# Side work of GpSimd moved out of the fronts of a four-layer cross-attention and expert kernel, with functions loaded ahead on ScalarE

## Chip, cores and metric

One Trainium2 chip, one of its cores. The metric is the device time of one execution in microseconds (us), as the median of several.

## What is computed

x has 4 batches of 512 tokens of 128 features (2048 tokens, 16 tiles of 128). There is a context of 77 tokens of 96 features per batch. Four layers follow one another, each of them

```
x = x + cross_attention_l(layernorm(x), context)
x = x + ffn_l(layernorm(x))
```

The attentions have 16 heads of 64, 8 of 128, 16 of 64 (with a null key and value, a mask of the context, and a layernorm of its output) and 16 of 8. The FFNs are mixtures of 8 experts of which each token takes two. In layer 0 all experts are computed for all tokens and weighted (SiLU). In layer 1 tokens are sent to slots (512 for each expert, exact GELU), with a shared expert for tokens that found no slot. In layer 2 all experts are computed and masked (SiLU), and each expert's output is scaled by a mean weight. In layer 3 tokens are gathered into slots (640 each, SiLU).

## The kernel before, in words

Each engine has a program of its own, written out by hand in order; semaphores join them. Every engine goes through the layers in the same stages:

- **attention(l)**: for each of 16 tiles, TensorE turns the tile, multiplies it with G (keys with the query weights folded in; 616 or 624 columns for 8 heads), VectorE takes the maximum and subtracts it, ScalarE takes Exp, VectorE sums and inverts, GpSimd multiplies (L1310), TensorE turns the probabilities (L610, L615) and multiplies them with VW (values with the output weights folded in, L630). ScalarE starts with two normalised tiles XN (`x_norm`, L1028) as soon as VectorE has the shift (L1507).
- **front(l)**: the layernorm of x for the FFN. VectorE computes variances, GpSimd the powers (`powers`, L1242, L1244), VectorE the rows RW, one instruction for each tile (L1518): 12 tiles first, the last 4 after the last tile of the attention (semaphore `f_xn`). TensorE turns four tiles at a time (L694), ScalarE copies the result to XTA (L1097, L1095), and TensorE computes the router's logits (L685, `gates`).
- **router(l)**: some 30 to 50 dependent small instructions on VectorE (top-2 of 8, places in the slots), with an Exp on ScalarE (L1103 to L1109) and sums on TensorE (L706, L707; L717; L723).
- **prep(l + 1)**: the keys and values of the next layer. TensorE multiplies keys for each chunk (L490), then one product for each head (L518), then the values (L522). The callback `between()` puts the router's TensorE part among the head products, after a quarter of them (layer 3's prep has no head products and calls it at its end). ScalarE evicts them (L985, L986, L989, L963). GpSimd's part, `prep` at L1246, clears VB (L1250, 3296 columns), and in layer 2 writes the null key (L1254), adds OFF to the keys to shut masked ones (L1258, 2464 columns, semaphore `keys_shut`) and writes the null values (L1264); in layer 1 it scales two weights FB (L1271); in layer 3 it makes BM4 and multiplies the keys into G (L1282). `blocks3` (L1294) writes layer 3's VB.
- **experts**: layer 0 `experts0`: GpSimd splits tokens into two float32r halves (L1333 to L1336), three products each on TensorE (L742 to L744), SiLU on ScalarE (L1118). Layer 1: GpSimd copies RW (L1404) and issues 32 indirect DMA writes of rows to slots in DRAM (L1411); SyncE loads the slots (XS) once all have landed; TensorE turns them (L872) and runs the experts (L897, L898, L908). While the writes go on, TensorE does the rest of prep and then the shared expert (`fallback`, L801, L802, L794), VectorE the `residual` (L1787). Layer 2 `experts2`: GpSimd splits the tokens, HI2 the high half (L1362, a copy) and XAL the low half (L1364, a subtraction); TensorE L827 to L832 and L843 in a loop of two rounds, ScalarE SiLU (L1154). `scale_down` (L1370) scales the down weights once the router is done. Layer 3: gathers (L1379).

The order on GpSimd after attention(l) is: `powers(2l + 1, 1)`, in layer 2 the split of tokens, `prep(l + 1)`, then the layer's expert work. On TensorE it is attention, front, prep(l + 1) with the router inside, experts, `project_values(l + 1)`.
## Time and profile before

| | us |
|---|---|
| median of 3 runs | 1014.75 (1014.53 to 1021.38) |
| the profiled execution | 1017.43 |
| its span, first to last instruction | 1015.5 |
| TensorE busy in the span | 824.3 (81%) |
| VectorE busy | 588.1 (58%) |
| ScalarE busy | 443.1 (44%) |
| GpSimd busy | 389.1 (38%) |
| mean granted TensorE clock | 0.894 of full |

PE is TensorE's matmuls, DVE VectorE, ACT ScalarE, POOL GpSimd. Times in rows are microseconds from the start of the span. In a row of the timeline the first number is the start, the second the busy time of the instructions merged in it, xN their count, and the bracket the idle time of the engine before them with what ended it.

### The profile page before, as it was taken

To read this page: it belongs to the slowest core of one execution; us is meant where nothing else is said; L and a number is where in the kernel's file an instruction comes from. 1 tells how busy PE (TensorE), PEld (TensorE's weight loads), DVE (VectorE), ACT (ScalarE), POOL (GpSimd) and SP (SyncE) were. 2 spreads that over 40 slices of the span, in tenths; PEclk is the share of its full clock that TensorE was granted. 3 is DMA by queue.
4 is the path that set the end of the run, shared out by engine and by line. 5 is a ranking of instruction groups with operands and counts; after the bars stand their busy time and mean duration, and the time that the engine had idled before them with its cause. 6 is when DMAs were issued, how large, how long until landed. Compare 5 with 4: busy or idle time off the path is not lost.

```text
span 1015.5 us, 16572 instructions
## 1 busy us (share of the span) xinstructions
PE 824.3 (81%) x5138; PEld 672.1 (66%) x5142; DVE 588.1 (58%) x1482; ACT 443.1 (44%) x1053; POOL 389.1 (38%) x385
## 2 busy tenths in 40 slices
PE   5989998899978967469939887579979985199991
PEld 2668876899966754236717666457757765199991
DVE  3158885354517966212269999633458985555544
ACT  3665553666635534223625453122346651044430
POOL 1324443111112374726624444510324441367751
PEclk9799997999999985879969999789959997599996
DMA  8520000000003000124320000000020004121114
GB/s 297 178 83 1 0 1 1 1 0 0 1 10 147 1 1 21 45 67 151 98 93 2 0 0 1 0 1 1 0 94 1 1 2 135 21 32 32 46 38 136
DMA packets 32281, 44.12 MB, mean 43 GB/s; under 512 B 3826, under 2 KB 24596, under 8 KB 31458
## 3 DMA queue, kind: packets, MB, share of 16 engines
q1 hardware_dynamic: 27618, 35.38, 10.9%
q0 software_dynamic: 4608, 8.02, 3.2%
q8 instruction: 32, 0.52, 0.2%
q14 instruction: 23, 0.19, 0.1%
HBM read 29.61 MB, written 15.25 MB: 44 GB/s over the span
## 4 chain that ended last, share of the span: by engine, by line
PE 54%; issue 16%; DVE 13%; POOL 7%; ACT 5%; DMA 2%; another core or an unknown queue 1%; DVEq 0%; SPq 0%; POOLq 0%; ACTq 0%
PE PS L630 7%; PE PS L908 5%; PE PS L552 4%; PE PS L601 4%; PE PS L764 3%; PE PS L610 3%; POOL slots L1411 2%; PE PS L518 2%; POOL PR L1310 2%; PE PS L891 2%; PE PS L892 2%; PE PS L893 2%; PE PS L743 2%; PE PS L744 2%; PE PS L742 2%
## 5 line engine op out<-in xcount | busy, mean ns | idle before, releaser
L1310 POOL TENSOR_TENSOR PR<-PR,RI 128x616 f32<-128x616 f32 (+1 forms) x112 | 136.8, 1221 | 245.8 <-DVE RI L1566 245.8
L630 PE MATMUL PS<-VW,PT 128*128 128x128 f32 (+5 forms) x1120 | 155.6, 287 | 26.4 <-DVE ST L1522 16.7
L630 PEld LDWEIGHTS PS<-VW,PT 128*128 128x128 f32 (+2 forms) x1120 | 137.8, 196 | 48.6 <-issue 18.9
L1538 DVE TENSOR_REDUCE MX<-PS 128x8 f32<-128x616 f32 (+1 forms) x112 | 88.9, 794 | 72.3 <-PE PS L601 59.9
L1045 ACT ACTIVATE PT<-PS 128x512 f32<-128x512 f32 x112 | 66.7, 596 | 144.4 <-PE PS L615 144.4
L601 PE MATMUL PS<-G,XTB 128*128 (+3 forms) x320 | 100.9, 440 | 3.2 <-DVE PR L1549 3.0
L1899 DVE TENSOR_TENSOR HS<-PS,GS 128x384 f32<-128x384 f32 (+2 forms) x80 | 42.4, 529 | 102.5 <-ACT GS L1179 102.3
L1555 DVE TENSOR_REDUCE RS<-PR 128x8 f32<-128x616 f32 (+1 forms) x112 | 88.7, 792 | 10.0 <-ACT PR L1053 6.3
L1053 ACT ACTIVATE PR<-PR 128x616 f32<-128x616 f32 (+1 forms) x112 | 80.9, 723 | 27.3 <-DVE PR L1549 20.4
L601 PEld LDWEIGHTS PS<-G,XTB 128*128 128x128 f32 x320 | 55.5, 194 | 44.0 <-issue 41.8
L1801 DVE SCALAR_TENSOR_TENSOR HS<-PS,W,GS 128x128 f32<-128x128 f32 x144 | 41.6, 345 | 56.8 <-ACT GS L1118 56.8
L1179 ACT ACTIVATE GS<-PS 128x384 f32<-128x384 f32 (+2 forms) x80 | 37.5, 469 | 79.2 <-PE PS L893 53.5
L610 PE MATMUL PS<-CN,PR 128*128 128x128 f32 x448 | 69.5, 278 | 3.1 <-POOL PR L1310 3.1
L1549 DVE TENSOR_TENSOR PR<-PS,MX 128x616 f32<-128x616 f32 (+1 forms) x80 | 63.4, 793 | 0.1
L552 PE MATMUL PS<-AW,VB 128*128 128x128 f32 (+2 forms) x432 | 53.7, 279 | 5.3 <-ACT VB L999 4.1
L1379 POOL DMA_INDIRECT XS<-slots,GID x40 | 42.1, 1053 | 40.3 <-DVE SID L1699 28.4
L610 PEld LDWEIGHTS PS<-CN,PR 128*128 128x128 f32 x448 | 54.0, 144 | 4.6 <-POOL PR L1310 4.6
L1118 ACT ACTIVATE GS<-PS,S 128x128 f32<-128x128 f32 x144 | 42.2, 365 | 31.0 <-PE PS L744 24.4
L552 PEld LDWEIGHTS PS<-AW,VB 128*128 128x128 f32 (+2 forms) x432 | 49.6, 189 | 8.7 <-ACT VB L999 5.2
L1396 POOL DMA_INDIRECT made<-YS,SID x40 | 42.0, 1049 | 25.2 <-ACT YS L1190 15.4
L1242 POOL TENSOR_TENSOR SM<-SM,NH 128x16 f32<-128x16 f32 (+2 forms) x12 | 24.9, 2072 | 69.8 <-DVE SM L1495 41.0
L891 PE MATMUL PS<-H 128*128 128x256 f32 (+1 forms) x128 | 45.2, 353 | 2.6 <-DVE XSL L1891 2.6
(254 smaller groups left out, 1799.3 us busy)
## 6 DMA issues: line engine op xcount, KB each, us to landing
made<-XS SPq DMA_DIRECT2D x2, 2048.0 KB, 21.5
AW<-in_aw SPq DMA_DIRECT2D x2, 2048.0 KB, 7.6
RW<-made SPq DMA_DIRECT2D x16, 256.0 KB, 4.9
WS<-in_ew SPq DMA_DIRECT2D x8, 384.0 KB, 3.2
WK<-in_ew SPq DMA_DIRECT2D x3, 768.0 KB, 5.7
WG<-in_ew SPq DMA_DIRECT2D x3, 768.0 KB, 8.2
slots<-XS SPq DMA_DIRECT2D x1, 2064.0 KB, 14.2
XS<-slots SPq DMA_DIRECT2D x8, 258.0 KB, 3.0
```

Of the source, the lines that this page charges most:

```text
L552: op = mm(acc, lhs, AW[:, w0 + j * P:w0 + (j + 1) * P], start=(n == 0), stop=(n == len(ws) - 1 and not bias))
L601: op = mm(flat[:, a:z], lhs[:, par, :], g[:, a:z], start=True, stop=True)
L610: mm(PS[:, 4, c * P:(c + 1) * P], src[:, c * P:(c + 1) * P], ident, is_transpose=True, start=True, stop=True)
L630: op = mm(acc, PT[0:m, c, :], VW[0:m, batch_of(t), hf * 5 + c, :], start=(hf == 0 and c == 0), stop=end)
L891: mm(acc, WH3[:, k, w:w + P], XH3[:, k, cols], start=True, stop=False)
L908: op = mm(PS[:, 4 + (k * G + g) % 2, j * P:(j + 1) * P], HS[:, q, j * P:(j + 1) * P], w_down[:, (2 * H + c) * P:(2 * H + c + 1) * P], star ...
L1045: A(PT[:, 0:4, :], PS[:, 4, :].rearrange("p (c n) -> p c n", n=P), ACT.Copy).then_inc(pte_ready, 1)
L1053: A(p, p, ACT.Exp).then_inc(exp_ready, 1)
L1310: g.tensor_tensor(p, p, RI[:, q, :].unsqueeze(2).to_broadcast([P, 8, KEYS[l]]), ALU.mult).then_inc(prob_ready, 1)
L1538: v.tensor_reduce(mx, scored(q), AX.X, ALU.max).then_inc(max_ready, 1)
L1549: v.tensor_tensor(prview(l, ph * H + hf), scored(q), MX[:, q, :].unsqueeze(2).to_broadcast([P, 8, KEYS[l]]), ALU.subtract).then_inc(sub_re ...
L1555: v.tensor_reduce(RS[:, q, :], prview(l, ph * H + hf), AX.X, ALU.add).then_inc(sum_ready, 1)
```

## The change

1. GpSimd's memset of VB in layer 0's front, with what follows it, waits for all rows of that front (`f_xn`); so does the split of tokens in layer 2.
2. Layer 2's null columns, OFF addition and memset of VB go from GpSimd to VectorE, as `shut_keys`, behind layer 1's router and ahead of the residual. TensorE calls `between()` ahead of its wait for them.
3. GpSimd's prep(3) goes behind `scale_down`.
4. The high half HI2 in layer 2 is copied by ScalarE straight from PSUM, behind each XTA copy; TensorE waits for it before it uses the bank again.
5. `load_kind(func)` on ScalarE is an activation of one column of a small tile KIND, at the start of each attention (Exp) and of `experts0` and `experts2` (Silu).

```diff
@@ TensorE
                         if h == 0:
                             pe.wait_ge(p_ev, n0 + k)
                             if l == 2:
+                                between()
                                 pe.wait_ge(null_in, 1)
                                 pe.wait_ge(keys_shut, 1)
-                        if h == g // 4:
+                        if h == g // 4 and l < 2:
                             between()
...
                     if b >= 2:
                         pe.wait_ge(f_xta, B * l + b - 1)
+                        if l == 2:
+                            pe.wait_ge(x2_hi, b - 1)
...
                     pe.wait_ge(un_made, 1)
+                    pe.wait_ge(x2_hi, B)
...
-                pe.wait_ge(x2_halves, 2 * B)
+                pe.wait_ge(x2_halves, B)
@@ ScalarE
+            def load_kind(func):
+
+                A(KIND[:, 1:2], KIND[:, 0:1], func)
+
...
             def first_blocks(l):
-                act.wait_ge(vb_zero, l + 1)
                 if l == 2:
+                    act.wait_ge(vb_zero2, 1)
                     act.wait_ge(null_in, 3)
+                else:
+                    act.wait_ge(vb_zero, l + 1)
...
+                load_kind(ACT.Exp)
                 act.wait_ge(shift_ready, l + 1)
                 x_norm(0, 0)
...
                         A(dst, PS[:, 4 + b % 2, :], ACT.Copy).then_inc(f_xta, 1)
+                    if l == 2:
+                        A(HI2[:, b * S:(b + 1) * S], PS[:, 4 + b % 2, :], ACT.Copy).then_inc(x2_hi, 1)
...
+                load_kind(ACT.Silu)
                 act.wait_ge(r_done, 1)
...
                 n0, N = UP2, len(PLAN2)
+                load_kind(ACT.Silu)
                 act.wait_ge(un_turned, 1)
...
             act.wait_ge(const_in, 80)
+            act.wait_ge(kinds_made, 1)
@@ GpSimd
             def prep(l):
-                if l < 3:
+                if l < 2:
 
                     wait(pool, p_ev, PREP0[l])
+                    wait(pool, f_xn, T * l)
                     g.memset(VB[:, :, :], 0.0).then_inc(vb_zero, 1)
                     pool.wait_ge(vb_zero, l + 1)
-                if l == 2:
-                    pool.wait_ge(vb_ready, BLOCKS0[2])
...
             def split_input2():
 
+                pool.wait_ge(f_xn, T * 3)
                 for b in range(B):
                     pool.wait_ge(f_gate, B * 2 + b + 1)
+                    pool.wait_ge(x2_hi, b + 1)
                     x_b, hi = XTA[:, b * S:(b + 1) * S], HI2[:, b * S:(b + 1) * S]
-                    g.tensor_copy(hi, x_b).then_inc(x2_halves, 1)
-                    pool.wait_ge(x2_halves, 2 * b + 1)
                     g.tensor_tensor(XAL[:, b * S:(b + 1) * S], x_b, hi, ALU.subtract).then_inc(x2_halves, 1)
...
+            g.memset(KIND[:, :], 0.0).then_inc(kinds_made, 1)
...
                 if l == 2:
                     split_input2()
-                if l < 3:
-                    prep(l + 1)
                 if l == 0:
+                    prep(1)
                     experts0()
                 if l == 2:
                     scale_down()
+                    prep(3)
                     blocks3()
@@ VectorE
+            def shut_keys():
+
+                dve.wait_ge(vb_ready, BLOCKS0[2])
+                v.memset(VB[:, :, :], 0.0).then_inc(vb_zero2, 1)
+                dve.wait_ge(p_ev, PREP0[2] + CHUNKS[2])
+                v.tensor_copy(KV[:, :, B * NK:B * NK + 1], null_k.unsqueeze(1).to_broadcast([P, 8, 1])).then_inc(null_in, 1)
+                k_all = KV[:, :, 0:B * NK]
+                v.tensor_tensor(k_all, k_all, OFF[:, :, :].rearrange("p b k -> p (b k)").unsqueeze(1).to_broadcast([P, 8, B * NK]),
+                                ALU.add).then_inc(keys_shut, 1)
+                dve.wait_ge(vb_zero2, 1)
+                for hh in range(2):
+                    r = 64 * hh
+                    c = PADV + hh * KEYS[2]
+                    v.tensor_copy(VB[r:r + 64, :, c:c + 1], CN[r:r + 64, C_COL + 2:C_COL + 3].unsqueeze(1).to_broadcast([64, 8, 1])).then_inc(null_in, 1)
...
                 router(l)
                 if l == 1:
+                    shut_keys()
                     residual()
```

## Rows read from the trace of the kernel before

**Rows 1.** What TensorE waited for: us in total, times, longest us

```profile
PE PS L872 <- DMA XS<-slots: 18.7, 1, 18.7
...
PE PS L694 <- DVE RW L1518: 14.5, 4, 6.1
```

**Rows 2.** Timeline, VectorE: the last four rows in layers 0, 1, 2, 3

```profile
161.35 3.41 DVE L1518 TENSOR_SCALAR RW<-X,SM 128x128 f32<-128x128 f32 x4 [1.12 <-POOL SM L1242]
...
370.69 3.81 DVE L1518 TENSOR_SCALAR RW<-X,SM 128x128 f32<-128x128 f32 x4 [1.12 <-POOL SM L1242]
...
647.29 3.84 DVE L1518 TENSOR_SCALAR RW<-X,SM 128x128 f32<-128x128 f32 x4 [1.13 <-POOL SM L1242]
...
848.05 1.12 DVE L1518 TENSOR_SCALAR RW<-X,SM 128x128 f32<-128x128 f32 x4 [1.12 <-POOL SM L1242]
```

**Rows 3.** Timeline, GpSimd: side work in fronts 1 and 2

```profile
371.58 2.84 POOL L1250 MEMSET VB<- 128x3296 f32 x1
...
380.06 2.34 POOL L1404 COPY RW<-RW 128x512 f32<-128x512 f32 x4
...
647.90 1.26 POOL L1364 TENSOR_TENSOR XAL<-XTA,HI 128x512 fp32r<-128x512 f32 x1
...
658.60 2.82 POOL L1282 TENSOR_TENSOR G<-KV,BM 128x308 f32<-128x308 f32 x4
```

**Rows 4.** Timeline, VectorE: router instructions in layers 1 and 2

```profile
378.92 0.92 DVE L1475 TENSOR_TENSOR SM<-SM 128x16 f32<-128x16 f32 x2 [4.42 <-PE PS L685]
...
381.80 0.74 DVE L1475 TENSOR_TENSOR RT<-RT,SM 128x128 f32<-128x128 f32 x1
...
658.14 0.29 DVE L1629 SCALAR_TENSOR_TENSOR RT<-RT,CN 128x128 f32<-128x128 f32 x1
...
660.89 0.68 DVE L1629 SCALAR_TENSOR_TENSOR RT<-RT,CN 128x128 f32<-128x128 f32 x1
```

**Rows 5.** ScalarE: groups (busy, mean ns, idle before), then timeline at attentions 1, 3

```profile
L1154 ACT ACT_TABLE_LOAD x2 | 2.6, 1283 | 4.3 <-remote 4.3
...
L1118 ACT ACT_TABLE_LOAD x1 | 1.3, 1283 | 0.6 <-PE PS L744 0.6
...
L1208 ACT ACTIVATE gcol<-CN 128x1 f32<-128x1 f32 x1 | 0.2, 203 | 8.6 <-DMA AW<-in_aw 8.6
```

```profile
303.33 0.87 ACT L1028 ACTIVATE XN<-X,SM 128x128 f32<-128x128 f32 x2
...
306.92 1.28 ACT L1053 ACT_TABLE_LOAD   x1
...
737.29 0.88 ACT L1028 ACTIVATE XN<-X,SM 128x128 f32<-128x128 f32 x2 [0.58 <-DVE SM L1507]
```

```profile
306.98 0.80 DVE L1549 TENSOR_TENSOR PR<-PS,MX 128x616 f32<-128x616 f32 x1
```

**Rows 6.** VectorE's timeline; the 32 slot writes (ns minimum/median/maximum, first and last start)

```profile
889.06 0.82 DVE L1891 TENSOR_TENSOR XSL<-XTS,H 128x640 fp32r<-128x640 f32 x1
...
396.11 4.20 DVE L1787 TENSOR_SCALAR X<-X,SM 128x128 f32<-128x128 f32 x16
```

```profile
L1411 POOL DMA_INDIRECT slots<-RW,IX x32: 971/971/1222, 394.9 to 434.7; - x32
```

**Rows 7.** Timeline, TensorE: head products 5 to 16, values, end of shared expert

```profile
387.70 1.41 PE L518 MATMUL PS<-KV,AW 64*128 64x309 f32 x4
...
400.66 7.08 PE L522 MATMUL PS<-CTM,AW 96*128 96x308 f32 x16 [0.20 <-ACT G L986]
...
419.87 1.16 PE L794 MATMUL PS<-FB,HS 128*128 128x128 f32 x8 [0.52 <-DVE HS L1833]
```

**Rows 8.** Stretches: length, busy PE, PEld, DVE, ACT, POOL, clock, DMA share, GB/s

```profile
164.80:173.00 8.20, 8.19 (x28) 6.60 (x29) 3.01 (x10) 2.16 (x5) 2.60 (x8) 0.50 0.00 1
439.80:446.10 6.30, 5.52 (x10) 2.54 (x11) 0.00 (x0) 1.28 (x2) 0.00 (x0) 0.50 0.00 1
848.00:849.00 1.00, 0.19 (x2) 0.10 (x1) 0.95 (x4) 0.21 (x1) 0.01 (x1) 0.94 0.98 221
```

More of the change, by code:

```diff
@@ L181, in fused_decoder_kernel @@
         BAR = sb("BAR", [P, E, P // 2], BF16)
+        KIND = sb("KIND", [P, 2])
         PS = ctx.enter_context(nc.psum_tensor("PS", [P, 8, 512], F32))
@@ L219, in fused_decoder_kernel @@
         p_mm, p_ev, vb_ready = sem("p_mm"), sem("p_ev"), sem("vb_ready")
-        vb_zero, null_in, gk_done = sem("vb_zero"), sem("null_in"), sem("gk_done")
+        vb_zero, vb_zero2, null_in, gk_done = sem("vb_zero"), sem("vb_zero2"), sem("null_in"), sem("gk_done")
+        kinds_made = sem("kinds_made")
         keys_shut, less_ready = sem("keys_shut"), sem("less_ready")
@@ L248, in fused_decoder_kernel @@
         w3_hi, w3_split, x3_hi, x3_split = sem("w3_hi"), sem("w3_split"), sem("x3_hi"), sem("x3_split")
-        w2_halves, x2_halves = sem("w2_halves"), sem("x2_halves")
+        w2_halves, x2_hi, x2_halves = sem("w2_halves"), sem("x2_hi"), sem("x2_halves")
         up_halves, t_split = sem("up_halves"), sem("t_split")
@@ L1246, in prep @@
             def prep(l):
-                if l < 3:
+                if l < 2:
                     wait(pool, p_ev, PREP0[l])
+                    wait(pool, f_xn, T * l)
                     g.memset(VB[:, :, :], 0.0).then_inc(vb_zero, 1)
                     pool.wait_ge(vb_zero, l + 1)
-                if l == 2:
-                    pool.wait_ge(vb_ready, BLOCKS0[2])
-                    g.tensor_copy(KV[:, :, B * NK:B * NK + 1], null_k.unsqueeze(1).to_broadcast([P, 8, 1])).then_inc(null_in, 1)
-                    pool.wait_ge(mask_made, 2)
-                    pool.wait_ge(p_ev, PREP0[2] + CHUNKS[2])
-                    k_all = KV[:, :, 0:B * NK]
-                    g.tensor_tensor(k_all, k_all, OFF[:, :, :].rearrange("p b k -> p (b k)").unsqueeze(1).to_broadcast([P, 8, B * NK]),
-                                    ALU.add).then_inc(keys_shut, 1)
-                    pool.wait_ge(null_in, 1)
-                    for hh in range(2):
-                        r = 64 * hh
-                        c = PADV + hh * KEYS[2]
-                        g.tensor_copy(VB[r:r + 64, :, c:c + 1], CN[r:r + 64, C_COL + 2:C_COL + 3].unsqueeze(1).to_broadcast([64, 8, 1])).then_inc(null_in, 1)
-                        pool.wait_ge(null_in, 2 + hh)
                 if l == 1:
```

## The prediction

> **What bounds the kernel now.** I read three views in this order: what ended TensorE's idle time, then the four fronts on VectorE and GpSimd in order of time, then ScalarE's table loads. TensorE is the engine on the path in most of the span, and its long waits are few. It waits 18.7 us for the first slots of layer 1's experts and 14.5 us in four waits for the last four normalised rows of each front [rows 1]. Those four rows are four equal instructions. In layer 3 they take 1.12 us together, in layers 0, 1 and 2 they take 3.41, 3.81 and 3.84 us [rows 2]. What differs is GpSimd: in the first three layers it does side work in that very stretch, a memset of 2.84 us or copies and subtractions of up to 1.26 us [rows 3], and the rows end just behind it. So VectorE is held by GpSimd, and TensorE by VectorE. The same holds in the router: a two-input addition over 128x128 takes 0.29 us alone and 0.68 us while GpSimd multiplies G [rows 3, 4]. Last, ScalarE's table loads of 1.28 us stand right before functions that somebody waits for [rows 5].
>
> **Layer 0.** The memset of VB and the two scalings of FB now wait for all 16 rows. Rows: 3.41 - 1.12 = 2.3 us off, all on the path, since TensorE's transposes wait for the last row. The memset is only needed by ScalarE's VB blocks some 15 us later, and GpSimd's splits of the tokens come before TensorE reaches the experts. Silu loaded ahead: ScalarE sat idle 0.6 us before that load [rows 5]; the load moves into this gap, plus a one-column activation of 0.20 us (its nearest row is a one-column copy [rows 5]), so 0.6 - 0.20 = 0.4 us is gained. Before layer 0's attention no Exp load stood at all; the new one-column Exp costs 0.2 us. Layer 0: -2.5 us.
>
> **Head of layer 1's attention.** Here loading ahead hurts. ScalarE goes from the last VW copy straight into the first normalisation at 303.33, with no idle time [rows 5], so load and dummy put 1.28 + 0.20 = 1.5 us before the first XN, and all that follows waits for it. Before, the load ended at 308.20 and VectorE's subtraction at 307.78, so the load in its old place cost 0.4 us [rows 5]. That is a loss of 1.1 us at least. TensorE's gap grows by the same 1.5 us, so its clock may fall to half for the first scores; bounds 1.1 and 2.7 us (of the 3.65 us from the first normalisation to the first subtraction [rows 5], the 1.6 or so that are TensorE's would take twice as long), I take +1.9.
>
> **Front and router of layer 1.** GpSimd no longer clears VB, adds OFF or writes the null columns; it goes straight to the four copies of RW, 2.34 us together, 0.6 us each [rows 3]. Three of them don't wait for the last rows, so the fourth row can still be held by one copy: the rows end some 0.7 us later than in a clean front. 3.81 - 1.12 - 0.7 = 2.0 us off. In the router, two small additions took 0.92 us beside the OFF addition (some 0.4 alone), one wide one 0.74 instead of 0.29 [rows 4]: 1.0 us off. So slot numbers and the 32 indirect writes come 3.0 us earlier: the first at 391.9 instead of 394.9 [rows 6]. These writes, not TensorE, set when the experts start.
>
> **The work moved to VectorE.** Behind the router VectorE clears VB (3296 columns), adds OFF (2464 columns) and writes small columns. An addition over 640 columns took 0.82 us [rows 6], so 2464 at the same cost per column beyond a fixed part are 2.7 us. For VectorE's memset no row of this size exists; GpSimd's took 2.84 us [rows 3]; bounds 1.5 and 3.2, I take 3.0. With two small copies: 5.9 us. The router ended at 396.1 [rows 6], now 393.1, so the keys are shut at 399.1. On TensorE the between-call (slot sums) goes ahead of that wait, so the router isn't held; behind the wait stand 16 head products, 8 value products and the shared expert. The last 12 heads took 387.70 to 400.66, and all to the end of the shared expert 33.3 us [rows 7]; four more heads at the same 1.08 us give 37.6 us. End: 399.2 + 37.6 = 436.8. The slots came at 439.8 (end at 421.0 plus the 18.7 us wait) and come now at 436.8 plus what VectorE's new work costs the writes. The first write took 1.22 us, beside small VectorE work, the others 0.97 [rows 6]; bounds 0 and 5.7 us (both long instructions hold GpSimd), I take 0.5, because the residual's 16 instructions beside the writes show no such hold. Start at 437.3 instead of 439.8: -2.5 us. So the cover of 18.7 us is used up to within half a microsecond: from here on a later shut costs one for one.
>
> The Trainium skill, page "SBUF — State Buffer", section "Who interferes with whom", has a VectorE copy or tensor_scalar in a two-port mode lock GpSimd out for its whole length, a two-input addition only against GpSimd's reads, and a memset not at all. By that page the writes would lose nearly nothing here, and the sum would be 0.5 us lower; its lock for the rows of a front agrees with [rows 2, 3].
>
> TensorE's long idle stretch before the experts is gone: it ends its shared expert and starts turning the first slots half a microsecond later. Before, the first 6.3 us of the experts ran at half clock (0.50) with 5.5 us of busy TensorE [rows 8]; at full clock that is half, 2.8 us off. I count it: -2.8.
>
> **Layer 2.** GpSimd's split waits for the rows: 3.84 - 1.12 = 2.7 us off. The HI2 copies move to ScalarE behind each XTA copy; ScalarE is idle there, only the next batch but one waits for them, and nothing is late. The G products move behind scale_down, out of the router: three VectorE instructions slowed by 0.39 us each (one of them stands in [rows 4]), 1.2 us, of which I give back 0.4, since the last XAL subtraction (1.26 us [rows 3]) can now meet another one: -0.8. Their new place is covered until the VB blocks of layer 3 are wanted. Silu loaded ahead hides under the router, and the load inside the experts' loop, taken in each of its two rounds [rows 5], goes: 2 x 1.28; TensorE has a product of its own to do beside each, which covers a part, so between 0 and 2.6, and I take 2.2, as the gate that waits for the load is the first of its round. Layer 2: -5.7 us. Attention of layer 2: ScalarE is idle long before it, 0.
>
> **Head of layer 3's attention.** ScalarE waited 0.58 us for the shift before its first normalisation [rows 5]. 1.28 + 0.20 - 0.58 = +0.9 us; the old load there stood in idle time.
>
> **Sum.** -2.5 + 1.9 - 2.5 - 2.8 - 5.7 + 0.9 = -10.7 us. The profiled execution took 1017.43 us (span 1015.5); it would be 1006.7. Against the median of 1014.75, some 2.7 us below that one, 1004.0.
>
> **Rivals.**
> (1) No clock gain in layer 1: TensorE has small gaps here too (shared expert, then the wait for XTS), and the clock falls all the same. For it: in layer 3's clean front it had begun to fall within the microsecond in which the rows were written, 0.94 at 848 to 849 [rows 8]. Against: the gap is half a microsecond. 1004.0 + 2.8 = 1006.8.
> (2) Layer 0's clock stays up too. TensorE's gap before its last transposes shrinks by the 2.3 us; the 8.2 us after it ran at half clock [rows 8] and would take up to 4.1 us less. For it: the small gap. Against: the clean front of layer 3 has the same four rows in its gap, and its clock fell [rows 8]. 1004.0 - 3.5 = 1000.5.
> (3) VectorE's long instructions hold GpSimd's writes by their full 5.7 us, and the experts start cold: 1006.8 + 5.2 = 1012.0. For it: the write of 1.22 us [rows 6]. Against: only a quarter of a microsecond.
> (4) Slower than before: VectorE's addition over KV is held by the stream of writes, as a row of the front is by a memset, and gets through only when they end, 391.9 + 32 x 1.28 = 432.9. Then keys are shut at 435.6, TensorE ends its shared expert at 473.2 and the experts start 33.4 us later than before: 1006.8 + 2.5 + 33.4 = 1042.7. It decides from a shut later than 407, some 8 us past my 399. Against it: the 16 residual instructions beside the writes took 4.20 us, 0.26 each [rows 6].
> (5) The change doesn't do what it says: the loads inside layer 2's loop stay, and the dummies only add. The line of layer 0's experts has one single load though its body loops [rows 5], which speaks against. 1004.0 + 2.2 = 1006.2. The Trainium skill, page "ScalarE activation tables: per-element evaluation and per-set limits", section "Table sets in the compiler and the runtime", says that the loads are placed per block; by that page the loop's load would stay, as this rival has it.
>
> **How the numbers follow.** Forecast 0.38, (1) 0.28, (2) 0.16, (3) 0.09, (4) 0.03, (5) 0.06. The range 999.0 to 1011.0 holds the forecast, (1), (2), (5) and part of (3); its ends are (2) with layer 1's head at its cheap bound, and (3) with a memset at its short bound. A measurement of this kernel can tell about 1% from no change, 10.1 us, so the line is at 1004.6. Below it: (2), some two thirds of the forecast and little of (1), 0.45. Above 1024.9: (4) and a little for what I don't see, 0.04. Between: 0.51.
>
> **What would show it.** The four last rows at 1.1 us in layers 0 and 2 and about 1.8 in layer 1; no table load in the experts' loop; a load at the head of layer 1's attention with nothing idle before it; the first write at 392; TensorE's wait for the first slots under 2 us, with the clock at 1.0 behind it. Wrong it would be if a write takes far over 1 us beside VectorE's memset, if TensorE ends its shared expert well after the slots are in, or if the rows still take over 3 us.

## The result and the profile after

The changed kernel took 1005.06 us (median of 4 runs, 1001.07 to 1007.86) beside 1016.29 us for the kernel before on the same chip: a ratio of 0.9886, 95% interval 0.9855 to 0.9918. In a second series it took 1002.11 us (999.94 to 1005.14) beside 1017.26, ratio 0.9845 (0.9816 to 0.9874). So the change brings 1.1 to 1.5%. The forecast was 1004.0. The profiled execution took 1004.48 us, its span is 1002.6 (before 1015.5).

To see where 12.9 us went, I cut the span into stages that each kernel has: the first normalised tile XN of each attention, and the start of the last four rows RW of each front. The two kernels differ in each stage by what the change did and by what TensorE's clock happened to do, so the experiments below take them apart. "L1 to slots" runs from the last four rows to TensorE's first turning of XS, "L1 experts" from there to layer 2's first XN.

| stage, us | before | after | difference |
|---|---|---|---|
| start to first XN | 57.79 | 60.71 | +2.92 |
| attention 0 | 103.56 | 103.54 | 0.0 |
| layer 0: last rows to XN | 141.98 | 138.19 | -3.8 |
| attention 1 | 67.36 | 67.04 | -0.3 |
| L1 to slots | 69.07 | 66.23 | -2.8 |
| L1 experts | 83.28 | 80.57 | -2.7 |
| attention 2 | 124.25 | 124.49 | +0.2 |
| layer 2: last rows to XN | 90.00 | 85.15 | -4.85 |
| attention 3 | 110.76 | 108.58 | -2.2 |
| layer 3 | 167.45 | 168.10 | +0.65 |

**The rows.** The timeline of VectorE and of GpSimd, the changed kernel:

```profile
164.25 1.11 DVE L1524 TENSOR_SCALAR RW<-X,SM 128x128 f32<-128x128 f32 x4 [1.12 <-POOL SM L1260]
...
369.48 1.11 DVE L1524 TENSOR_SCALAR RW<-X,SM 128x128 f32<-128x128 f32 x4 [1.12 <-POOL SM L1260]
...
640.77 1.12 DVE L1524 TENSOR_SCALAR RW<-X,SM 128x128 f32<-128x128 f32 x4 [1.14 <-POOL SM L1260]
```

```profile
369.41 1.01 POOL L1262 TENSOR_TENSOR SM<-SM,NH 128x4 f32<-128x4 f32 x1
370.37 2.36 POOL L1409 COPY RW<-RW 128x512 f32<-128x512 f32 x4
```

All four fronts now write their rows in 1.1 us, where three took 3.4 to 3.8 [rows 2]. In layer 1 GpSimd's copies start at 370.37, before the rows end at 370.59, and hold nothing in these 0.2 us.

**Layer 1, the writes and the shut keys.** VectorE, then GpSimd, then TensorE:

```profile
388.11 0.18 DVE L1671 CAST IX<-RK 128x32 int32<-128x32 f32 x1
...
390.88 2.81 DVE L1792 MEMSET VB<- 128x3296 f32 x1 [0.37 <-issue]
393.61 0.11 DVE L1794 COPY KV<-CN 128x8 f32<-128x8 f32 x1
393.63 2.71 DVE L1796 TENSOR_TENSOR KV<-KV,OFF 128x2464 f32<-128x2464 f32 x1
396.26 0.36 DVE L1802 COPY VB<-CN 64x8 f32<-64x8 f32 x2
```

```profile
389.32 1.22 POOL L1416 DMA_INDIRECT slots<-RW,IX  x1 [16.60 <-issue]
390.85 0.98 POOL L1416 DMA_INDIRECT slots<-RW,IX  x1 [0.30 <-issue]
392.13 0.97 POOL L1416 DMA_INDIRECT slots<-RW,IX  x1 [0.31 <-issue]
393.41 0.97 POOL L1416 DMA_INDIRECT slots<-RW,IX  x1 [0.30 <-issue]
394.68 2.50 POOL L1416 DMA_INDIRECT slots<-RW,IX  x1 [0.30 <-issue]
397.49 0.97 POOL L1416 DMA_INDIRECT slots<-RW,IX  x1 [0.30 <-issue]
```

```profile
396.44 1.40 PE L521 MATMUL PS<-KV,AW 64*128 64x309 f32 x4 [14.23 <-DVE VB L1802]
...
435.71 0.63 PE L878 MATMUL PS<-CN,XS 128*128 128x128 f32 x4 [1.34 <-DMA XS<-slots]
```

The first write stands 19.8 us behind the start of the last rows, 24.2 before. One write took 2.50 us instead of 0.97; it began while the addition over KV ran. TensorE waits 1.34 us for the slots (18.7 before, [rows 1]), and its clock is 1.00 when it turns them.

**Table loads.** Two of the groups by line and form of ScalarE (busy, mean ns of one, then the idle time before):

```profile
L968 ACT ACT_TABLE_LOAD x5 | 6.4, 1283 | 0.1
L968 ACT ACTIVATE KIND<-KIND 128x1 f32<-128x1 f32 x6 | 1.2, 203 | 0.1
```

No load is left at the line of layer 2's experts, where two stood [rows 5]. The one at layer 1's head stands between the last VW copy and the first XN, as forecast (ScalarE's timeline):

```profile
300.75 0.27 ACT L1032 ACTIVATE VW<-PS 104x128 f32<-104x128 f32 x1
301.03 1.28 ACT L968 ACT_TABLE_LOAD   x1
302.33 0.20 ACT L968 ACTIVATE KIND<-KIND 128x1 f32<-128x1 f32 x1
302.44 0.86 ACT L1040 ACTIVATE XN<-X,SM 128x128 f32<-128x128 f32 x2
```

### The profile page after: what moved, and what is told of

Its sections match the earlier page's. It is cut to its first block, busy times and chain, and to the rows that moved or that the text cites. A ratio compares the mean times of both kernels' runs of the same rounds, so it can differ in the third digit from the quotient of the medians.

```text
span 1002.6 us, 16584 instructions
## 1 busy us (share of the span) xinstructions
PE 822.6 (82%) x5142; PEld 672.0 (67%) x5142; DVE 585.4 (58%) x1487; ACT 444.9 (44%) x1062; POOL 380.0 (38%) x377
## 4 chain that ended last, share of the span: by engine, by line
PE 56%; issue 15%; DVE 13%; POOL 7%; ACT 6%; DMA 2%; DVEq 0%; SPq 0%; POOLq 0%; ACTq 0%
PE PS L633 7%; PE PS L555 5%; PE PS L914 5%; PE PS L604 4%; PE PS L770 3%; PE PS L613 3%; POOL slots L1416 3%; POOL PR L1315 2%; PE PS L897 2%; PE PS L898 2%; PE PS L521 2%; PE PS L899 2%; PE PS L849 2%; PE PS L749 2%; PE PS L750 2%
## 5 line engine op out<-in xcount | busy, mean ns | idle before, releaser
L555 PE MATMUL PS<-AW,VB 128*128 128x128 f32 (+2 forms) x432 | 56.7, 289 | 5.3 <-ACT VB L1009 4.1
L555 PEld LDWEIGHTS PS<-AW,VB 128*128 128x128 f32 (+2 forms) x432 | 52.5, 198 | 8.8 <-ACT VB L1009 5.2
L521 PE MATMUL PS<-KV,AW 64*128 64x308 f32 (+2 forms) x80 | 33.7, 692 | 17.8 <-DVE VB L1802 14.2
```

The lines of the kernel that those rows point to most:

```text
L521: mm(PS[:, bk_, 0:n], AW[r:r + dh, 2048 + j * P:2048 + (j + 1) * P], KV[r:r + dh, j, 0:n], start=True, stop=True).then_inc(p_mm, 1)
L555: op = mm(acc, lhs, AW[:, w0 + j * P:w0 + (j + 1) * P], start=(n == 0), stop=(n == len(ws) - 1 and not bias))
```

## The experiments

Twelve kernels ran. Their stages, read from one profile each, in us:

| kernel | start | att. 0 | L0 | att. 1 | L1 to slots | L1 exp. | att. 2 | L2 | att. 3 | L3 |
|---|---|---|---|---|---|---|---|---|---|---|
| changed_again | 60.13 | 104.00 | 139.73 | 66.44 | 65.29 | 80.60 | 125.29 | 85.16 | 108.92 | 167.54 |
| rows_wait_only | 56.00 | 103.57 | 140.09 | 68.36 | 69.16 | 83.44 | 124.26 | 88.18 | 107.91 | 168.03 |
| no_silu_load | 53.96 | 104.61 | 140.38 | 68.11 | 69.46 | 82.94 | 125.27 | 87.62 | 110.75 | 167.10 |
| no_exp_load | 57.11 | 103.56 | 138.24 | 67.37 | 66.85 | 80.36 | 125.76 | 84.52 | 108.92 | 168.01 |
| exp_load_later | 59.03 | 103.56 | 136.67 | 69.53 | 66.98 | 82.56 | 127.06 | 84.40 | 109.57 | 167.94 |
| exp_load_layer2 | 55.39 | 103.56 | 138.17 | 66.41 | 66.40 | 83.60 | 124.51 | 84.29 | 108.84 | 168.03 |
| shut_on_gpsimd | 56.91 | 104.36 | 139.30 | 66.78 | 68.86 | 83.07 | 124.26 | 84.63 | 107.92 | 167.71 |
| three_kinds | 57.15 | 104.60 | 138.26 | 66.42 | 71.38 | 83.79 | 124.23 | 84.84 | 108.72 | 168.21 |
| addition_first | 56.08 | 104.61 | 138.28 | 66.59 | 68.34 | 83.95 | 124.61 | 85.42 | 110.76 | 167.36 |
| before_filler | 54.48 | 103.56 | 142.12 | 67.36 | 69.02 | 82.66 | 124.60 | 90.30 | 107.71 | 167.39 |
| filler_fronts | 56.28 | 104.37 | 138.58 | 66.51 | 66.98 | 79.80 | 125.89 | 83.35 | 107.40 | 169.34 |
| filler_and_exp | 57.29 | 103.56 | 133.67 | 68.55 | 66.98 | 79.79 | 123.18 | 80.42 | 108.94 | 167.52 |

**changed_again.** The same code once more.

> The changed kernel once more, as it is, beside the three that follow. Theory: from the first XN on it is what it was (941.9 us in its first profile) where the clock falls in the same places, and some microseconds more where it falls in one more; the time to the first XN, which lay between 54.0 and 60.7 us in the profiles so far, moves the total by up to 6 us of its own. Rival: a stage that nothing touches (layer 1's experts at 80.6 us, layer 0 at 138.2) is the same to a tenth in each profile, so every difference seen is an edit's.

Median 1002.11 us, profile span 1003.1. The rival, that an untouched stage is the same to a tenth, fell: layer 0 took 139.73 instead of 138.19, layer 1 to its slots 65.29 instead of 66.23, with no edit between them. TensorE's clock accounts for layer 0. Windows behind layer 0's rows, in the changed kernel and then in its repetition (the granted clock is the third number from the right):

```profile
164.00:180.00 16.00, 14.92 (x54) 9.35 (x53) 7.09 (x23) 7.05 (x17) 6.26 (x10) 0.79 0.00 1
```

```profile
164.00:180.00 16.00, 14.92 (x48) 10.00 (x48) 6.79 (x23) 5.97 (x15) 6.09 (x10) 0.68 0.00 1
```

TensorE is busy for the same 14.92 us in both, at 0.79 and at 0.68 of full clock, 54 against 48 matmuls. So a stage of one profile can be off by 1.5 us, the start by 6 us (54.0 to 60.7 over all profiles), and differences below that are read inside a stage, from one mark to the next.

**rows_wait_only**, the kernel before with the two waits alone:

```diff
                     wait(pool, p_ev, PREP0[l])
+                    if l == 1:
+                        wait(pool, f_xn, T * l)
                     g.memset(VB[:, :, :], 0.0).then_inc(vb_zero, 1)
...
             def split_input2():
+                pool.wait_ge(f_xn, T * 3)
```

> The kernel before, with two waits alone: GpSimd's clearing of VB in layer 0's front and its split of tokens in layer 2's front wait for all rows of the front. Theory: layer 0's stretch from its last four rows to layer 1's first XN (142.0 us before) shortens by the rows' 2.3 us and by about 2.4 us of clock, since TensorE's shorter gap leaves it less time at half clock: 137.3. In layer 2 the rows bring 2.7 us: 90.0 to 87.3. Layer 1 unchanged. Total some 7 us under the kernel before. Rival: the clock gain of layer 0 came from the Silu load, and the rows alone bring 2.3 us there: 139.7, total 5 us under.

1008.6 us, ratio 0.9919 (0.9892 to 0.9946). Rows 1.11 and 1.12 us in layers 0 and 2, layer 1's rows still 3.81. Layer 0 gained 1.9 us, not 4.7: the rival was right that the rest is not the rows'. Layer 2 gained 1.8: its first gate stands 23.16 us behind the start of the rows, 24.98 before. The total of 7.4 us under the kernel before is what was expected, but not for the reason given: the two stages bring 3.7 us of it, and in the profile the start (1.8 us shorter) and attention 3 (2.9 us shorter), which the edit does not touch, bring more than that.

**no_silu_load**, the changed kernel less the two lines:

```diff
-                load_kind(ACT.Silu)
                 act.wait_ge(r_done, 1)
...
-                load_kind(ACT.Silu)
                 act.wait_ge(un_turned, 1)
```

> The changed kernel without the two Silu loads ahead of the experts of layers 0 and 2. Theory: the load returns in front of the first gate of layer 0 (0.4 to 0.5 us on the path) and inside the loop of layer 2's experts, once in each of two rounds (2.2 us, at most 2.6): the stretch from layer 2's last four rows to layer 3's first XN goes from 85.2 to 87.4, the total up by 2.6. Rival: the load left the loop for another edit of the change; then it stays out, and layer 2 keeps its 85.2 us.

1009.16 us, ratio 0.9930 (0.9907 to 0.9952). The lines of ScalarE in this kernel's trace:

```profile
L1169 ACT ACT_TABLE_LOAD x2 | 2.6, 1283 | 4.3 <-remote 4.3
```

The load is back in the loop, twice, so the Silu ahead of it took it out. Layer 2 gets 2.5 us longer: its first gate moves from 20.32 to 21.76 us behind the rows (+1.4) and its last gate from 47.41 to 48.43 behind the first (+1.0; 48.45 before). Some 4.1 us lie between the medians of this kernel and of the changed one (1009.16 and 1005.06), 2.6 were expected: in layer 0 the load costs more than its 0.5 us. There TensorE waits 2.54 us for the first product of the gates, 1.73 in the changed kernel, and then its clock falls. Windows of this kernel and of the changed one, at the same place:

```profile
182.00:183.00 1.00, 1.00 (x6) 1.00 (x5) 0.00 (x0) 0.47 (x2) 0.34 (x2) 0.50 0.00 0
```

```profile
187.00:188.00 1.00, 1.00 (x11) 1.00 (x10) 0.00 (x0) 0.88 (x3) 0.69 (x3) 1.00 0.00 0
```

Four profiles have the load in its old place (before, rows_wait_only, before_filler, this one) and in each the clock falls to 0.50 here; from the first turning of HS to the last product of UH with XH they take 94.3 to 94.6 us. The ten profiles with Silu ahead show no fall there and take 92.7 to 93.0. From the first product with XH to the first turning of HS it is 4.6 us in the kernel before and 4.1 in the changed one, 0.5 less. So loading Silu ahead is worth 0.5 + 1.6 = 2.1 us in layer 0.

**no_exp_load** and **exp_load_later**. The first takes the Exp loads out, the second puts them behind the two first normalisations:

```diff
-                load_kind(ACT.Exp)
                 act.wait_ge(shift_ready, l + 1)
                 x_norm(0, 0)
                 x_norm(1, 1)
+                load_kind(ACT.Exp)
```

> The changed kernel without its Exp loads ahead of the attentions. Theory: in layers 1 and 3 the table load of 1.28 us and the one-column activation of 0.20 us stood ahead of the first normalisation, and all that follows waited. Without them the stretch from the last four rows of layer 0's front to the first XN of layer 1 (138.2 us in the changed kernel) is 1.5 us shorter, and from the first XN to the last four rows (67.0) some 0.4 us longer, since the load now stands behind the first subtraction. In layer 3 the first XN comes 0.9 to 1.5 us sooner. In all 2 to 2.5 us less, 1002.6 where the changed kernel has 1005.1. Rival: the automatic load only moves to another place on the path, and the sum is within 0.5 us of the changed kernel. The clock of TensorE at the heads can move either by 2 us, so the stages decide, not the total.

> The changed kernel with the Exp load of each attention behind the two first normalisations instead of ahead of them, where ScalarE waits for TensorE's transpose. Theory: the load hides but for a part: TensorE's first transpose and the copy XTB that it waits for come about 1 us after the normalisation, so up to 0.6 us of 1.48 is still in the way there, and nothing of it behind the first subtraction. Heads of layers 1 and 3 each 1 to 1.5 us shorter than in the changed kernel, the total some 2.5 us less. Rival: the copy XTB is on the path from the first microsecond, so the load costs there what it cost ahead, and the total is that of the changed kernel.

no_exp_load took 1002.07 us, ratio 0.9862 (0.9842 to 0.9883). From the end of the last VW copy to XN in layer 1 it goes from 1.42 us to -0.1 (ScalarE's records overlap), as expected, but layer 0 as a whole did not shorten: TensorE's clock fell while it made layer 1's values, where 20 products took 4.12 us instead of 2.49. Attention 1 got 0.3 longer. Layer 3's XN came 0.6 sooner. Attention 2 got 1.3 us longer; the load there stands 2.7 us behind XN, at 516.15. exp_load_later took 1006.31 (ratio 0.9886, 0.9847 to 0.9924). Its timeline of ScalarE:

```profile
299.26 0.87 ACT L1040 ACTIVATE XN<-X,SM 128x128 f32<-128x128 f32 x2
300.15 1.28 ACT L968 ACT_TABLE_LOAD   x1
301.44 0.20 ACT L968 ACTIVATE KIND<-KIND 128x1 f32<-128x1 f32 x1
301.55 0.26 ACT L1048 ACTIVATE XTB<-PS 128x128 f32<-128x128 f32 x1
```

My theory fell, its rival held: XTB is copied 0.93 us behind the start of XN in no_exp_load and 2.29 us behind it here, so the load stands on the path with nearly its whole length. Attention 1 grew by 2.5 us over the changed kernel and attention 2 by 2.6, a part of both by the clock. Of three places at layer 1's head the old one is the cheapest. From the end of the last VW copy to the start of the second Exp it is 9.3 us with the load ahead of XN (the changed kernel), 8.0 with it behind XN and 7.1 with it in front of the first Exp (no_exp_load, and the kernel before). There it costs 0.4 us: the first Exp starts 1.24 us behind the start of the subtraction, 0.83 where no load stands between. So the dearest place costs 2.3 us more than the cheapest: 1.5 for the load and its activation, less these 0.4, and 1.2 because TensorE's clock falls to 0.50 behind the longer wait, so that the first subtraction starts 4.80 us behind XN instead of 3.65.

**exp_load_layer2**:

```diff
-                load_kind(ACT.Exp)
+                if l == 2:
+                    load_kind(ACT.Exp)
```

> The changed kernel with its Exp load kept ahead of layer 2's attention alone. Theory: that load stands in idle time (without it layer 2's attention took 125.8 us instead of 124.5), those of layers 1 and 3 stand on the path (XN later by 1.48 and by 0.6 to 0.9), and behind the first subtraction the load costs 0.3 to 0.4. Time from the end of the last VW copy to the first XN in layer 1 is 0 instead of 1.4 us, layer 1's attention 67.4, layer 2's 124.4, layer 3's 108.9 or less; total 1.5 to 2 us under the changed kernel run beside it. Rival: layer 2's 1.3 us came from the clock, which fell 2 us sooner in that run, not from the load; then layer 2's attention differs by clock alone, and this kernel is as fast as the one without any Exp load.

1002.0 us beside 1002.11 for the changed kernel: no difference in the total. Inside the stages XN follows the VW copy at once in layer 1, and layer 2 is 0.9 us shorter, as the theory has it. For attention 2 the rival is the better reading. It took 124.25 us in the kernel before, with the load in the same place as in no_exp_load (2.7 us behind XN), and 125.29 in changed_again with the load ahead; in the two long ones the clock came back 2 us later. So in layer 2 the Exp load can stand ahead of XN or in its old place, but not between XN and XTB, where exp_load_later had it (XTB 2.29 us behind XN instead of 1.08). In the profile of exp_load_layer2 3.0 us were lost to the clock: layer 1's experts took 83.60 us, since the clock fell there after a wait of 1.52 us.

**shut_on_gpsimd**, part 2 undone (as in the kernel before, `prep(2)` on GpSimd ahead of the writes, `between()` behind a quarter of the heads):

```diff
                 if l == 1:
-                    shut_keys()
                     residual()
...
                 if l == 1:
+                    prep(2)
                     scatter(l)
```

> The changed kernel with the clearing of VB, the null columns and the OFF addition of layer 1 back on GpSimd, ahead of the copies of RW, and the slot sums back behind a quarter of the head products; all else stays changed. Theory: all that layer 1 gained goes with it: the last four rows take 3.8 us again instead of 1.1, the first write comes 4.3 us later after them (24.2 instead of 19.8), the time from the last four rows to the turning of the first slots goes from 66.2 to 69.1, TensorE waits 18 us there, and the experts run their first 6 us at half clock, 2.7 us more. Total 5.5 us over the changed kernel. Rival: the experts' clock has another reason than TensorE's wait, and they keep their 80.6 us to layer 2's first XN, so the total is only 2.8 over.

Rows of layer 1 3.81 us, first write 24.06 us behind them, wait for the slots 17.9 us, clock 0.50, 68.86 us to the slots and 83.07 for the experts: each within 0.3 us of what was expected. So part 2 is worth 2.6 us to the slots (3.6 by the profile of changed_again) and 2.5 in the experts. The total does not show it: 5.5 us over the changed kernel were expected, and 1005.74 us (ratio 0.9906, 0.9872 to 0.9939) is 0.7 and 3.6 us over the changed kernel's two medians, with an interval that reaches into both of theirs.

**three_kinds** adds, behind layer 1's residual on VectorE and on a tile that nobody reads:

```diff
                 dve.wait_ge(xres_done, T)
+                half = [PR[:, 2 * i:2 * i + 2, :] for i in range(2)]
+                link(v.memset(PR[:, :, :], 0.0))
+                for i in range(3):
+                    link(v.memset(PR[:, :, :], 0.0))
+                for i in range(3):
+                    link(v.tensor_tensor(PR[:, :, :], PR[:, :, :], PR[:, :, :], ALU.add))
+                for i in range(6):
+                    link(v.tensor_copy(half[1], half[0]))
```

> The changed kernel with extra work on VectorE behind layer 1's residual, beside the indirect writes that GpSimd issues: four clearings of 2496 columns, three two-input additions of 2496 columns and six copies of 1248 columns, on a tile that nobody reads. In the changed kernel one write took 2.50 us, the others 0.97; it stood beside the OFF addition and the small copies. Theory: the two-input addition holds a write (each of the three brings one write of 2 to 3 us), the clearing does not. Rival 1: the small copies held it, and the copies here hold writes too, the additions do not. Rival 2: none of them does; writes stay at 0.97 throughout, and the one at 2.50 waited for something else. The slots come later by what the writes lose, 4 to 5 us under the theory, none under rival 2.

Timeline of VectorE, then of GpSimd:

```profile
405.78 2.14 DVE L1814 MEMSET PR<- 128x2496 f32 x1 [0.59 <-DVE PR L1814]
407.95 8.34 DVE L1816 TENSOR_TENSOR PR<-PR 128x2496 f32<-128x2496 f32 x3
416.33 5.03 DVE L1818 COPY PR<-PR 128x1248 f32<-128x1248 f32 x6
```

```profile
406.21 0.97 POOL L1416 DMA_INDIRECT slots<-RW,IX  x1 [0.30 <-issue]
407.49 0.97 POOL L1416 DMA_INDIRECT slots<-RW,IX  x1 [0.30 <-issue]
408.76 2.79 POOL L1416 DMA_INDIRECT slots<-RW,IX  x1 [0.30 <-issue]
411.86 2.48 POOL L1416 DMA_INDIRECT slots<-RW,IX  x1 [0.30 <-issue]
414.65 2.61 POOL L1416 DMA_INDIRECT slots<-RW,IX  x1 [0.30 <-issue]
417.57 1.38 POOL L1416 DMA_INDIRECT slots<-RW,IX  x1 [0.30 <-issue]
419.25 1.39 POOL L1416 DMA_INDIRECT slots<-RW,IX  x1 [0.30 <-issue]
420.94 1.26 POOL L1416 DMA_INDIRECT slots<-RW,IX  x1 [0.30 <-issue]
422.51 0.97 POOL L1416 DMA_INDIRECT slots<-RW,IX  x1 [0.31 <-issue]
```

The theory holds and rival 1 does in part. Beside the four clearings each write takes 0.97 us. Each of the three additions of some 2.8 us holds one write, which is done 0.8 to 1.0 us after the addition ends. The copies hold too, by 0.3 to 0.4 us each. The writes end 6.1 us later than they would (4.97 beside the additions, 1.12 beside the copies), TensorE waits 7.6 us for the slots, and the clock is 0.50 at the start of the experts (83.79). The kernel ran once, in 1009.41 us.

**addition_first**:

```diff
-                v.memset(VB[:, :, :], 0.0).then_inc(vb_zero2, 1)
...
                                 ALU.add).then_inc(keys_shut, 1)
+                v.memset(VB[:, :, :], 0.0).then_inc(vb_zero2, 1)
                 dve.wait_ge(vb_zero2, 1)
```

> The changed kernel with VectorE's OFF addition ahead of its clearing of VB, so the keys are shut 2.8 us sooner. Theory: nothing is won, since the slots set the experts' start. TensorE starts its head products 2.8 us sooner, ends its shared expert so much sooner and waits 4 us for the slots instead of 1.3; the clock falls in that wait, and layer 1's experts take 82.5 to 83 us instead of 80.6: 2 us slower than the changed kernel. One write is held as before, the third or fourth instead of the fifth. Rival: the clock falls only in waits far longer than 4 us, and the kernel is the same within 0.5 us in each stage.

1007.04 us (999.29 to 1009.14; ratio 0.9880, 0.9844 to 0.9916), 4.9 over changed_again, though the intervals overlap. The write beside the addition took 2.96 us, TensorE waited 5.52 us for the slots, the clock fell to 0.50 before it turned them, and the experts took 83.95 us. Shutting the keys sooner won nothing, and 3.4 us of the experts' time went to the clock. Of the 2.1 us that "L1 to slots" grew over the changed kernel, 1.6 stand before the first write, which starts ahead of all that this edit moved.

**before_filler**, the kernel before with

```diff
                 down(B - 1)
+                pe.wait_ge(p_ev, values_made(2))
+                for i in range(19):
+                    mm(PS[:, 7, :], FB[:, F1["g"]:F1["g"] + P], XTA[:, 0:S], start=True, stop=True)
```

> The kernel before, with 19 products of 128x512 (0.86 us each at full clock, of FB and XTA into an unused bank) on TensorE behind layer 1's shared expert, where it waited 18.7 us for the slots. Nothing else is done or moved. Theory: TensorE's long idle stretch makes the clock fall, and the experts begin at half clock; with the stretch filled they begin at full clock, and the time from the turning of the first slots to layer 2's first XN falls from 83.3 to 80.5 us, as in the changed kernel. The turning starts at the same time after the rows, 69.1 us. Rival: the clock falls at the experts for another reason (their own first microseconds), and the time stays at 83.3.

1012.68 us, ratio 0.9971 (0.9946 to 0.9996). The filling left a wait of 2.35 us. The clock was 1.00 up to 436.0 and 0.70 in the microsecond in which the turning starts (436.54), then 0.50. So the experts took 82.66 us, 0.6 less than before and not 2.8. Neither side came out: the clock did not fall in the stretch that was filled, but it fell behind the wait that was left.

Read over all profiles, the wait for the slots and layer 1's experts:

| wait, us | experts, us | clock |
|---|---|---|
| 0 (filler_and_exp) | 79.79 | stays |
| 0.85 (no_exp_load) | 80.36 | stays |
| 1.00 (exp_load_later) | 82.56 | falls |
| 1.05 (filler_fronts) | 79.80 | stays |
| 1.34 (after) | 80.57 | stays |
| 1.52 (exp_load_layer2) | 83.60 | falls |
| 1.73 (changed_again) | 80.60 | stays |
| 2.35 to 7.61 (4 kernels) | 82.66 to 83.95 | falls |
| 17.9 to 18.8 (3 kernels) | 83.07 to 83.44 | low before it |

From 2.35 us on it fell in each profile; below 1.8 it fell in two of six that waited at all. With the clock up the experts take 79.8 to 80.6 us, otherwise 82.6 to 84.0.

**filler_fronts** and **filler_and_exp** put products that nobody reads where TensorE waits. The first has 5, 3, 16 and 5 in the four fronts, the six wide ones and the twelve. The second has none in layer 3's front, more at layer 2's head and behind layer 1's shared expert, and Exp ahead of layer 2 only:

```diff
+            def keep_busy(n, cols=P):
+                for _ in range(n):
+                    mm(PS[:, 2, 0:cols], ident, CN[:, 0:cols], start=True, stop=True)
...
                 for b in range(B):
+                    if b == B - 1:
+                        keep_busy((5, 3, 16, 0)[l])
                     pe.wait_ge(f_xn, T * l + (b + 1) * TPB)
...
                 if l == 2:
+                    keep_busy(6, 512)
                     pe.wait_ge(r_count, 2)
...
+                if l == 2:
+                    pe.wait_ge(e_mul, UP2)
+                    keep_busy(18, 512)
                 if l == 3:
                     pe.wait_ge(gk_done, B)
+                    pe.wait_ge(e_mul, UP2 + B * len(PLAN2))
+                    keep_busy(12)
...
                 down(B - 1)
+                pe.wait_ge(e_mul, B)
+                keep_busy(5)
...
-                load_kind(ACT.Exp)
+                if l == 2:
+                    load_kind(ACT.Exp)
```

> The changed kernel with products on TensorE that nobody reads (128x128, 0.17 us each, and six of 128x512), put where it waits: 5, 3, 16 and 5 ahead of the last four rows of the fronts of layers 0 to 3, six wide ones ahead of layer 2's router sum, twelve at the head of layer 3's attention. Theory: the granted clock falls in these places because of TensorE's waits; filled, it stays up, and of the half-clock stretches (6.5 us in layer 0, 17 in layer 2's router, 17 at the head of layer 3) that part in which TensorE is on the path halves: 6 to 10 us off the total. Rival: the clock falls all the same, since other small waits stay, and each product that outlasts its wait costs; total up by 0 to 3 us.

> The changed kernel with products on TensorE that nobody reads where it waits: 5, 3 and 16 narrow ones ahead of the last rows of fronts 0 to 2, six wide (128x512) ahead of layer 2's router sum, five narrow behind layer 1's shared expert, 18 wide at the head of layer 2's attention and 12 narrow at layer 3's; none in layer 3's front, where the first try lost 1.2 us; Exp load ahead of layer 2's attention alone. Theory: layer 0's first expert product 16 us after the rows (17.1 in the changed kernel), its gate in layer 2 at 18.6 (20.3), experts of layer 1 80 us in this run too, layer 2's attention 122 instead of 124.5 since its first tiles no longer run at half clock, layer 3's end as before. Total 995 where the changed kernel is 1005. Rival: the wide products at layer 2's head outlast the wait or are made up for elsewhere, and the total is that of the first filler kernel, 998 to 999.

filler_fronts took 998.67 us, ratio 0.9806 (0.9766 to 0.9846); filler_and_exp 991.81 us (987.57 to 995.88), ratio 0.9748 (0.9719 to 0.9778), the best kernel of the study and 1.0% under the changed kernel beside it. Windows of filler_and_exp behind layer 0's rows, at layer 2's head and in layer 2's router, then the same stretches of the changed kernel:

```profile
161.00:177.00 16.00, 15.39 (x72) 9.82 (x72) 6.93 (x23) 9.40 (x20) 5.98 (x9) 1.00 0.00 1
...
490.00:515.00 25.00, 23.13 (x85) 12.42 (x84) 16.84 (x61) 7.38 (x18) 6.98 (x3) 1.00 0.47 149
633.00:657.00 24.00, 21.33 (x118) 15.20 (x118) 11.36 (x35) 7.65 (x11) 11.63 (x14) 1.00 0.00 1
```

```profile
498.00:523.00 25.00, 7.22 (x27) 4.34 (x27) 16.97 (x62) 5.35 (x14) 5.42 (x3) 0.66 0.40 130
641.00:665.00 24.00, 15.69 (x69) 11.52 (x70) 10.31 (x33) 6.46 (x9) 11.69 (x14) 0.64 0.00 1
```

The clock stays at 1.00 in all three. The first expert product of layer 0 comes 14.43 us behind the rows (17.12), layer 2's first gate 16.41 (20.32). Attention 2 gained 1.3 us over the changed kernel, not 2.5; attention 1 lost 1.5, as the clock fell in it for 7 us. The products in layer 3's front seem to be a loss: layer 3 took 169.34 us with them in the one profile that has them, 167.1 to 168.2 in every other. The twelve at layer 3's head were too many. TensorE in filler_and_exp (each product counts as two), then ScalarE:

```profile
712.92 2.94 PE L688 MATMUL PS<-CN 128*128 128x128 f32 x24 [0.64 <-ACT VW L1046]
715.70 0.27 PE L581 MATMUL PS<-CN,XN 128*128 128x128 f32 x1
```

```profile
713.44 0.88 ACT L1054 ACTIVATE XN<-X,SM 128x128 f32<-128x128 f32 x2 [0.58 <-DVE SM L1528]
716.01 0.28 ACT L1062 ACTIVATE XTB<-PS 128x128 f32<-128x128 f32 x1 [1.69 <-PE PS L581]
```

Each took 0.23 us, not 0.17, so the turning of the first XN started behind them, and XTB came 2.57 us behind XN, where it comes 1.08 us behind it in exp_load_layer2, which has the same code there without them. So the fastest kernel may still give up to 1.5 us away at this place.

## Why the prediction held, point by point

**Layer 0, forecast -2.5.** Without the Exp load at its end, which the forecast counts under the next point, it is 5.3 us shorter (142.09 to 136.77 us from the rows to the last VW copy). The rows alone are 1.9 of it, not 2.3 (rows_wait_only). The Silu load was mis-sized: forecast 0.4, measured 2.1, because TensorE's wait behind it also decided over the clock of the first expert products. Some 1.3 us more came from a shorter stretch at half clock behind the rows in this profile; changed_again, the same code, did not have it. Rival (2), that layer 0's clock would stay up, did not hold, but came near in this profile: behind the start of the rows it fell at 2.4 us and rose at 9.2, where it fell at 1.5 and rose at 11.7 before. The steps that failed are the price of the Silu load and the use of layer 3's front as the pattern for the clock.

**Head of layer 1, forecast +1.9.** XN came 1.5 us later, attention 1 is 0.3 shorter: +1.2, inside the bounds of 1.1 to 2.7, nearer to the lower. The clock fell as feared, for 3 us, and up to the second Exp the loss is 2.3 us (9.3 against 7.1). A part came back because in the kernel before the clock fell as well, some 10 us behind XN, and in the changed kernel it stayed up there. The forecast did not have that fall.

**Layer 1 to the slots, forecast -2.5, measured -2.8** (-3.8 in the repetition). Its terms were off in both directions. The indices came 4.35 us sooner, not 3.0: the copies of RW did not hold the fourth row (0.7), and VectorE's wait from the end of the rows to the router's first instruction went from 4.4 to 3.8 us (0.7), which was not in the sum and whose cause is open. The router itself lost the 1.0 us of the forecast (VectorE is busy for 12.84 us from the end of the rows to the first write before, for 11.86 after). Clearing VB on VectorE took 2.81 us (3.0 forecast), the addition 2.71 (2.7), and the end of the shared expert came at 434.4, 64.9 us behind the start of the rows (436.8 - 370.7 = 66.1 forecast; its own terms, 393.1 + 5.9 + 37.6, give 436.6).
**Layer 1's experts, forecast -2.8, measured -2.7.** The mechanism is as written: where the clock stays at 1.00 the experts take 79.8 to 80.6 us, otherwise 82.6 to 84.0, and it stayed up only behind short waits. But rival (1) holds in part of the executions too: after waits of 1.00 and 1.52 us the clock did fall. The gain is real and not safe; an edit elsewhere can take it (exp_load_layer2, addition_first).

**Layer 2, forecast -5.7, measured -5.7** (from the start of the rows to the last VW copy 89.42 before and 83.73 after; the stage in the table holds 0.84 us of the next point as well). The terms were off, and their errors cancel, which is luck. Rows 1.8, not 2.7 (rows_wait_only); loads in the loop 2.5 (no_silu_load), 2.2 forecast; what is left, 1.4, is the router, the G products and the copies of HI2, 0.8 forecast. No run separates these three. Rival (5) is out: the load left the loop. The Trainium skill, page "ScalarE activation tables: per-element evaluation and per-set limits", section "Table sets in the compiler and the runtime", says that loads are placed per block; by that, as rival (5) reads it, the loop's load would have stayed, and the trace disagrees.

**Head of layer 3, forecast +0.9.** XN came 0.8 us later (0.58 us behind the last VW copy before, 1.42 after), as forecast, but attention 3 is 2.2 us shorter, which I had not in the sum. The half clock at its head lasts from 739.7 to 760.1 before and from 726.4 to 743.5 after: 20.4 against 17.1 us. Over all profiles the attention takes 107.4 to 110.8 us, and rows_wait_only and before_filler, which have the old code here, took 107.91 and 107.71. So the 2.2 us go with the clock and are no gain of the change; what sets it stays open.

**Sum.** -10.7 was forecast. The span shrank by 12.9, with +2.9 in the start, which lies between 54.0 and 60.7 us in the profiles, with and without the change. Without the start the stages shrank by 15.8 us, 5.1 more than forecast, of which 2.8 are layer 0's and 2.2 attention 3's. That the median came within 1.1 us of the forecast is therefore in part luck: the second series lies 1.9 us below the forecast. Rivals (3) and (4) are out: the residual took 4.41 us beside the writes, the addition 2.71.

## What to carry to other kernels

When an edit shortens a wait of TensorE by half a microsecond, look at the granted clock behind it: the clock paid 1.6 us in layer 0 and 2.7 in layer 1, about as much as the edits themselves, and where a wait is left it can fall in the next execution. If the engine waits anyway, products that nobody reads can keep the clock up; they kept it up in three stretches here, and they must end before the wait does. Move side work of GpSimd away from rows that somebody waits for, and keep two-input additions and copies on VectorE away from a stream of indirect writes; a clearing may stay.

## What the runs showed of the hardware

- A long two-input addition on VectorE holds one indirect write of GpSimd until it ends (2.48 to 2.96 us instead of 0.97, with additions of 2464 and 2496 columns); a copy of 1248 columns adds 0.3 to 0.4; a clearing adds nothing.
- A table load of 1.28 us left the loop of layer 2's experts when one activation with its function was placed ahead of the loop, and came back, once in each round, when that was taken out.
- At the head of layer 1's experts the granted clock fell from 2.4 to 1.2 GHz behind waits of 1.00 and 1.52 us and stayed up behind 1.34 and 1.73. In layer 0 the same code took 138.2 and 139.7 us, by a longer stretch at 1.2 GHz alone.
